# Three feed-forward groups moved into the T5 pair phase, a bf16 list of places, and an expert tail on three engines

## The edit

Three parts. (1) The three `first` calls for the first half of the tokens leave the choice phase; as `dense(0)`, `dense(1)` and `dense(2)` they stand in steps s = 16 and 17 of the pair phase on TensorE, and their ReLUs, half on ACT and half on DVE, in those engines' streams. Their hidden buffer lives across the two phases. (2) The list of places is multiplied in bf16: the token number is split into two parts that bf16 holds exactly, so `vals` has twice the columns, and `keep_list` adds the two results. `hots` and `vals` get buffers of their own. (3) In the tail SP loads the even tiles and ACT's queue the odd ones; ACT multiplies the first choice by its gate, DVE adds the gated second choice to `dst`, POOL adds the two.

```diff
@@ list_places
-        mm = pe.matmul(bank[:, 0:nb], k.hots[:, i, :], k.vals[:, i, 0:nb], start=(i == 0), stop=(i == 2 * NT - 1))
+        mm = pe.matmul(bank[:, 0:2 * nb], k.hots[:, i, :], k.vals[:, i, :, :].rearrange("p a b -> p (a b)"),
+                       start=(i == 0), stop=(i == 2 * NT - 1))
@@ plan_blocks
-    link(dve.tensor_tensor(vals, k.iota[:, 0:nb].unsqueeze(1).broadcast_to(full),
+    mine = k.passed[:, 0:2 * NT * nb].rearrange("p (i b) -> p i b", b=nb)
+    link(dve.tensor_tensor(mine, k.iota[:, 0:nb].unsqueeze(1).broadcast_to(full),
                            k.block[:].rearrange("p c t -> p (c t)").unsqueeze(2).broadcast_to(full), ALU.is_equal))
-    link(dve.tensor_tensor(vals, vals, k.home[:].rearrange("p c t -> p (c t)").unsqueeze(2).broadcast_to(full),
-                           ALU.mult))
+    for i in range(2):
+        link(dve.tensor_tensor(k.vals[:, :, i, :], mine,
+                               k.home[:, i].rearrange("p c t -> p (c t)").unsqueeze(2).broadcast_to(full), ALU.mult))
@@ keep_list
-    link(dve.tensor_scalar(choice, bank[:, 0:nb], 0.5, -0.75, ALU.mult, ALU.add))
-    link(dve.tensor_scalar(choice, choice, ROUND, None, ALU.add))
-    dve.tensor_scalar(k.token[:, 0:nb], choice, -ROUND, 0.0, ALU.add, ALU.max).then_inc(k.chosen, 1)
+    link(dve.tensor_copy(half, bank[:, 0:nb]))
+    link(dve.tensor_tensor(choice, bank[:, nb:2 * nb], half, ALU.add))
+    link(dve.tensor_scalar(half, choice, 0.5, -0.75, ALU.mult, ALU.add))
+    link(dve.tensor_scalar(half, half, ROUND, None, ALU.add))
+    dve.tensor_scalar(k.token[:, 0:nb], half, -ROUND, 0.0, ALU.add, ALU.max).then_inc(k.chosen, 1)
@@ expert_blocks_phase, SP
-            for t in range(NT):
+            for t in range(0, NT, 2):
                 sp.dma_start(k.gg[:, t, :, :].rearrange("p c d -> p (c d)"),
@@ expert_blocks_phase, POOL, ahead of its last dma_reset
+            for t in range(NT):
+                pool.wait_ge(k.half_sum, t + 1)
+                pool.wait_ge(k.summed, t + 1)
+                pool.tensor_tensor(dst[:, t, :], k.gg[:, t, 0, :], dst[:, t, :], ALU.add)
@@ expert_blocks_phase, ACT, at its end
+            for o in range(O_SLOTS):
+                act.wait_ge(k.back[o], 16 * len(range(o, nb, O_SLOTS)))
+            for t in range(1, NT, 2):
+                act.dma_start(k.gg[:, t, :, :].rearrange("p c d -> p (c d)"),
...
+            for t in range(NT):
+                act.wait_ge(k.row_in[t], 16)
+                act.activation(k.gg[:, t, 0, :], k.gg[:, t, 0, :], ACT.Copy, scale=k.gate[:, 0, t:t + 1]
+                               ).then_inc(k.half_sum, 1)
@@ expert_blocks_phase, DVE
-                for c in range(2):
-                    link(dve.scalar_tensor_tensor(dst[:, t, :], k.gg[:, t, c, :], k.gate[:, c, t:t + 1], dst[:, t, :],
-                                                  ALU.mult, ALU.add))
+                dve.scalar_tensor_tensor(dst[:, t, :], k.gg[:, t, 1, :], k.gate[:, 1, t:t + 1], dst[:, t, :],
+                                         ALU.mult, ALU.add).then_inc(k.summed, 1)
@@ t5_pair_phase, TensorE
+    dense_pairs = (pairs[0], pairs[0], pairs[1])
+            def dense(g):
+                pair, w, x = dense_pairs[g], b_layer.wi, k.xTs[:, :, 0:HALF]
+                for o in range(2):
+                    pe.matmul(pair[o][:], w[:, (2 * g + o) * P:(2 * g + o + 1) * P], x[:, 0, :], start=True, stop=False)
+                for o in range(2):
+                    mm = pe.matmul(pair[o][:], w[halves[o], FF + g * P:FF + (g + 1) * P], x[halves[o], 1, :],
+                                   start=False, stop=True)
+                mm.then_inc(k.l1_done, 1)
...
+                if s == units + 1:
+                    pe.wait_ge(k.relu_a, NT + 1)
+                    pe.wait_ge(k.relu_v, NT + 1)
+                    dense(1)
                 if 0 <= w < units:
                     pe.wait_ge(k.ctx_copied, w + 1)
...
                     mm.then_inc(k.projected, 1)
+                if s >= units:
+                    dense(0 if s == units else 2)
@@ t5_pair_phase, ACT: keep_dense(1) opens step 17, keep_dense(0) and (2) follow the second square of steps 16, 17
+            def keep_dense(g):
+                act.wait_ge(k.l1_done, NT + g + 1)
+                act.activation(k.hT[0][:, 2 * g, :], dense_pairs[g][0][:], ACT.Relu).then_inc(k.relu_a, 1)
@@ t5_pair_phase, DVE: keep_dense(1) opens step 17, keep_dense(0) and (2) follow norm(w, 1) of steps 16, 17
+            def keep_dense(g):
+                dve.wait_ge(k.l1_done, NT + g + 1)
+                dve.tensor_scalar(k.hT[0][:, 2 * g + 1, :], dense_pairs[g][1][:], 0.0, None, ALU.max).then_inc(k.relu_v, 1)
@@ t5_choice_phase, TensorE
             def second(t):
-                pe.wait_ge(k.hid_step, (t // 4 + 1) * FC)
+                if t >= 4:
+                    pe.wait_ge(k.hid_step, FC)
...
-            for i in range(2, 2 * FC, 2):
-                first(i)
+            for m in range(2, FC, 2):
+                first(m)
@@ buffers
-            k.hots = flat[:, 0:2 * NT * P].rearrange("p (i q) -> p i q", q=P)
-            k.vals = flat[:, 2 * NT * P:2 * NT * (P + nb)].rearrange("p (i b) -> p i b", b=nb)
+            k.hots = tensor(stack, f"{name}_hots", [P, 2 * NT, P], BF16)
+            k.vals = tensor(stack, f"{name}_vals", [P, 2 * NT, 2, nb], BF16)
```

More of the change, by code:

```diff
@@ L121, in allocate @@
     k.place = sb("place", [P, 2, NT])
-    k.home = sb("home", [P, 2, NT])
+    k.home = sb("home", [P, 2, 2, NT])
     k.block = sb("block", [P, 2, NT])
     k.slot = sb("slot", [P, 2, NT])
-    k.listed = sb("listed", [P, 2, NB_MAX])
+    k.listed = sb("listed", [P, 3, NB_MAX])
     k.square = sb("square", [P, 256])
@@ L1121, in keep_list @@
 def keep_list(k, dve, link, nb, bank):
-    choice, none = k.listed[:, 0, 0:nb], k.listed[:, 1, 0:nb]
+    choice, half, none = (k.listed[:, i, 0:nb] for i in range(3))
     dve.wait_ge(k.tabled, 1)
-    link(dve.tensor_scalar(choice, bank[:, 0:nb], 0.5, -0.75, ALU.mult, ALU.add))
-    link(dve.tensor_scalar(choice, choice, ROUND, None, ALU.add))
-    dve.tensor_scalar(k.token[:, 0:nb], choice, -ROUND, 0.0, ALU.add, ALU.max).then_inc(k.chosen, 1)
-    link(dve.tensor_scalar(none, bank[:, 0:nb], 0.0, SKIP, ALU.is_equal, ALU.mult))
-    link(dve.scalar_tensor_tensor(k.dest[:, 0:nb], bank[:, 0:nb], -1.0, none, ALU.add, ALU.add))
+    link(dve.tensor_copy(half, bank[:, 0:nb]))
[3 more added lines that the diff above has]
+    dve.tensor_scalar(k.token[:, 0:nb], half, -ROUND, 0.0, ALU.add, ALU.max).then_inc(k.chosen, 1)
+    link(dve.tensor_scalar(none, choice, 0.0, SKIP, ALU.is_equal, ALU.mult))
+    link(dve.scalar_tensor_tensor(k.dest[:, 0:nb], choice, -1.0, none, ALU.add, ALU.add))
 def fetch_first(pool, k, nb, weights):
@@ L1911, in keep_context @@
                 ins.then_inc(k.ctx_copied, 1)
+            def keep_dense(g):
+                act.wait_ge(k.l1_done, NT + g + 1)
+                act.activation(k.hT[0][:, 2 * g, :], dense_pairs[g][0][:], ACT.Relu).then_inc(k.relu_a, 1)
             for s in range(units + 2):
                 u, a, w, n = s, s - 1, s - 2, s + 1
+                if s == units + 1:
+                    keep_dense(1)
                 if u < units:
@@ L1924, in _ @@
                     square(w, 1).then_inc(k.squared_second, 1)
+                if s >= units:
+                    keep_dense(0 if s == units else 2)
                 if u < units:
@@ L2087, in _, with first @@
         def _(pe):
-            def first(i):
-                n, m = i // FC, i % FC
-                cols = slice(n * HALF, (n + 1) * HALF)
-                if i >= 4:
-                    pe.wait_ge(k.hid_step, i - 2)
-                banks = [k.bank[(i + o) % 4][:] for o in range(2)]
+            def first(m):
+                cols = slice(HALF, TOK)
+                if m >= 4:
+                    pe.wait_ge(k.hid_step, m - 2)
+                banks = [k.bank[(m + o) % 4][:] for o in range(2)]
                 for o in range(2):
@@ L2120, in _ @@
         def _(act):
-            for i in range(2 * FC):
-                act.wait_ge(k.l1_done, i + 1)
-                act.activation(k.hT[i // FC][:, i % FC, :], k.bank[i % 4][:], ACT.Relu).then_inc(k.hid_step, 1)
+            for m in range(FC):
+                act.wait_ge(k.l1_done, m + 1)
+                act.activation(k.hT[1][:, m, :], k.bank[m % 4][:], ACT.Relu).then_inc(k.hid_step, 1)
             act.wait_ge(k.std_in, 1)
@@ L2306, in build @@
                 with stage() as sub:
-                    k.hT = [tensor(sub, f"t5_hidden{i}", [P, FC, HALF]) for i in range(2)]
+                    k.hT.append(tensor(sub, "t5_hidden1", [P, FC, HALF]))
                     block_buffers(sub, "t5", blocks_for(8))
@@ L2468, in lay_out @@
         a[name] = np.repeat(m[None], P, axis=0)
-    token = 2.0 * np.arange(TOK, dtype=np.float32).reshape(NT, P).T
-    a["home"] = np.stack([token + 1.0, token + 2.0], axis=1)
```

(3 more changed lines are left out.)

5 lines of the change are left out of this document (3 added, 2 removed).

## The program it belongs to

```python
for i in range(L):                                  # 4 layers
    nx = t5_layer_norm(h, ln1[i])
    ... attention ...; h = h + ctx @ attn_o[i]
    nx = t5_layer_norm(h, ln2[i])
    y = relu(nx @ ffn_wi[i]) @ ffn_wo[i]            # 192 -> 768 -> 192
    if i in (1, 3):
        y = y + moe_ffn(nx, gate_w, w1, w2)         # top 2 of 8 experts per token
    h = h + y
```

## Baseline

| | us |
|---|---|
| median of 3 runs (lowest to highest) | 1698.43 (1698.11 to 1702.36) |
| the profiled execution's own time | 1692.17 |
| its span, first to last instruction | 1690.4 |
| TensorE matmuls busy | 1397.1 (83%) |
| DVE busy | 635.3 (38%) |
| POOL busy | 490.0 (29%) |
| ACT busy | 466.9 (28%) |
| mean granted clock of TensorE | 0.872 |

### One profiled run, no edit

One profiled execution on the slowest core, in us unless ns is written; L12 is line 12 of the kernel. 1 busy time (PEld: TensorE's weight loads), 2 busy tenths in 40 slices (PEclk: granted clock), 3 DMA queues, 4 the chain that ended last, 5 costly groups with the idle time before them and its releaser, 6 DMA issues. The chain is left out here.

```text
span 1690.4 us, 35669 instructions
## 1 busy us (share of the span) xinstructions
PE 1397.1 (83%) x14522; PEld 1100.6 (65%) x14522; DVE 635.3 (38%) x1663; ACT 466.9 (28%) x1236; POOL 490.0 (29%) x626
## 2 busy tenths in 40 slices
PE   6377854999997999499999899928749995876998
PEld 6164433788884899388877489914539994453656
DVE  2544663433334122243333322154451113453434
ACT  0430151434442112143344211104203331421121
POOL 0010173322232166232232136503215661330000
PEclk9687965999998899799999899959559997956999
DMA  4010202000001343300000334220033453010000
GB/s 129 0 29 13 75 15 88 4 3 2 9 11 68 120 145 120 129 2 2 3 11 13 119 101 166 92 65 4 27 125 118 153 183 125 3 59 0 29 28 19
DMA packets 40117, 101.73 MB, mean 60 GB/s; under 512 B 15856, under 2 KB 26228, under 8 KB 34864
## 3 DMA queue, kind: packets, MB, share of 16 engines
q0 software_dynamic: 18480, 58.56, 10.1%
q1 hardware_dynamic: 21472, 40.87, 7.7%
HBM read 137.95 MB, written 11.50 MB: 88 GB/s over the span
## 5 line engine op out<-in xcount | busy, mean ns | idle before, releaser
L1257 PE MATMUL bank<-t_ew,t_hg 128*128 128x192 f32 x552 | 97.2, 327 | 0.0
L1257 PEld LDWEIGHTS bank<-t_ew,t_hg 128*128 128x128 f32 x552 | 88.7, 190 | 0.2
L1495 DVE SCALAR_TENSOR_TENSOR h<-bank,cw,h 128x192 f32<-128x192 f32 x128 | 53.5, 418 | 88.4 <-PE bank L1418 71.7
L1289 ACT ACTIVATE t_hg<-bank 128x384 f32<-128x384 f32 x92 | 40.1, 488 | 167.9 <-PE bank L1245 167.9
L337 PE MATMUL bank<-ident,rows 128*96 128x128 f32 x96 | 21.9, 422 | 71.6 <-DVE rows L320 71.6
L1285 ACT ACTIVATE l_hg<-bank,l_ew 128x128 f32<-128x128 f32 x186 | 51.5, 375 | 96.8 <-PE bank L1245 96.8
L1815 PE MATMUL bank<-t_wo,t_ctx 128*128 128x192 f32 x384 | 74.9, 348 | 0.7 <-ACT t_ctx L1909 0.6
L2040 POOL TENSOR_SCALAR t_rstd<-t_ssq 128x1 f32<-128x1 f32 x64 | 12.2, 190 | 217.3 <-ACT t_junk L1892 217.2
L1241 PE MATMUL bank<-t_xgT,t_ew 128*128 128x128 f32 x552 | 71.7, 281 | 2.8 <-DVE t_xgT L1311 2.8
L1241 PEld LDWEIGHTS bank<-t_xgT,t_ew 128*128 128x128 f32 x552 | 69.3, 196 | 4.1 <-DVE t_xgT L1311 4.1
L1153 POOL DMA_INDIRECT t_ew<-in_t_moe,source x46 | 47.5, 1032 | 82.0 <-DVE t_og L1320 53.1
(11 more groups left out here) (343 smaller groups left out, 3088.3 us busy)
## 6 DMA issues: line engine op xcount, KB each, us to landing
t_qkv<-in_t_wqkv SPq DMA_DIRECT2D x9, 576.0 KB
t_wo<-in_t_wo SPq DMA_DIRECT2D x8, 576.0 KB
w<-in_l_w SPq DMA_DIRECT2D x8, 576.0 KB, 4.4
wA<-in_t_wqkv SPq DMA_DIRECT2D x2, 1728.0 KB
patches<-in_patches SPq DMA_DIRECT2D x8, 384.0 KB, 8.9
rows_in<-rows SPq DMA_DIRECT2D x24, 128.0 KB, 1.7
t_gg<-rows_out SPq DMA_DIRECT2D x16, 192.0 KB, 3.8
t_wi<-in_t_wi SPq DMA_DIRECT2D x3, 576.0 KB
```

The costliest lines, as they stand in the source:

```text
L1257: mm = pe.matmul(k.bank[6 + b % 2][:, 0:DIM], k.hg[b % 2][:, m, :], w[:, SPLIT + m * DIM:SPLIT + (m + 1) * DIM], start=(m == 0), stop=(m = ...
L1289: ins = act.activation(k.hg[b % 2][:, o:FC:2, :], hidden(b, o)[:, 0:FC // 2 * P].rearrange("p (m q) -> p m q", q=P), func)
L1495: ins = dve.scalar_tensor_tensor(out, src, k.cw[:, tile, bass.ds(col, 1)], out, ALU.mult, ALU.add)
```

## On the chip

The edit saved 1.1% of the run time.

The changed kernel takes 1680.05 us (median of four runs, 1677.79 to 1681.56) against 1698.27 (four runs of the kernel before, 1697.83 to 1702.36): ratio 0.9886, 95% interval 0.9856 to 0.9917, or 18.2 us less. The profiled execution took 1679.46 us (span 1677.7, mean granted clock 0.877). TensorE is busy 83% as before, 1385.0 us.

A forecast was written before the change was run, and what follows sets the result against it. TensorE's queue was taken to bound the kernel, in the choice phase with VectorE's chain next. Two passes -15.8, router -2.5 and tails +2.7 gave -15.6 us: from 1698.43 to 1683, range 1673 to 1690.

The forecast's parts named there:

- The start of `second`: Choice phase: with three groups and the float32 list gone, the path goes through VectorE; `second` starts 8.8 us earlier (8.0 to 10.0).
- `second`: Choice phase, second product: the clock falls after the idle wait here too, charged +0.3 us a pass (-1.7 to +3.4).
- Rival (c): Choice phase: idle wait and thinly fed list drop the clock, `second` runs all low; +13.8 us a pass, 1711; chance 0.04.
- Pair phase: Last two pair steps: three added groups mostly hidden or repaid by a higher clock; +0.6 us a pass (0 to +7.1).
- Rival (b): Last pair step: the clock stays low, about +7 us instead of +0.6 in each pass, 1696; chance 0.10.
- The gathers of the choice phase: Choice phase: row gathers issued by about 552.5 land behind the experts' weights; `second`, running to about 564, hides them by some 6 us.
- Router: 16-expert router: the list ends 0.1 to 0.3 us after the last one-hot instead of 4.1; -2.5 us (-0.5 to -2.8).
- rival (d): Router: the shorter list gains nothing because the weights' gathers close that phase; 1685 us; chance 0.07.
- Tail: Three tails: additions split between VectorE and POOL, taken not to overlap; +0.9 us each, +2.7 in all.
- So I take them as serial: Tail: POOL's and VectorE's additions run one after the other, eight times (0.42 + 0.594) = 8.1 us.
- The lower bound: Tail: POOL and VectorE overlap fully, ending at 694.7 instead of 696.70, -2.0 us each.
- Rival (a): Tail: the engines overlap, -6.0 us instead of +2.7 for the three tails, so 1674; chance 0.24.

## Looking back

### Why the prediction came out as it did

The prediction said 1683 us, and 1680.05 was measured. Its sum was -15.6; the touched stages gave -17.8. The terms:

- **The start of `second`**: 8.8 us earlier said, 8.5 and 8.1 measured. Term by term in the first pass: 1.45 of phase change, 4.59 for the first group (4.2 said), 0.39, then 7.07 of planning with the second multiplication (7.05 said), 3.23 of one-hots, 0.10 for what the list still needed (0.25 said). The view that bore it was the earlier trace rows: the time came from VectorE's chain, not from the 12.5 us that TensorE lost. The first group, taken at 4.2, is not steady: it takes 3.1 to 4.6 us in the profiles that have the groups in the pair phase, by when the clock falls in it. The bf16 writes of the one-hots cost nothing, as said: 3.23 us both times.
- **`second`**: +0.3 said, +1.2 and +1.1 measured, inside the bounds. The clock did fall, as said, and for longer than before (5.8 us of `second`, where it was 3.4); with the wait filled and the list short (`second` ahead of the list) it stays up. Rival (c), the whole of `second` at the low clock, is not seen: it was back by 554.
- **Pair phase**: +0.6 said, 0.0 and +0.3 measured. The mechanism held in each step: the first group in the wait, the clock at 1.00, the projection in 2.22 us. Rival (b), the clock staying low, was priced at about 7 us a pass. A group outside its cover costs as much (6 to 7), but by another path: the moved group, a wait for its banks and the products before it pay, not the projection.
- **The gathers of the choice phase** are hidden, as said: the last is issued at 553.21, the DMA engines are idle by 559, and `second` ends at 566.6.
- **Router**: -2.5 said, -1.8 measured. Counted from the last logits copy, its last gather is issued 2.7 us earlier, but from that issue to the next phase it now takes 13.3 us instead of 12.4: part of rival (d), rows that wait behind weights: the DMA engines are full until 1239, and the last gather lands behind that.
- **Tail**: +0.9 each said, -1.0, -0.9 and -0.2 measured. This is the step that failed: "So I take them as serial". It rested on one meeting of two instructions in the earlier trace rows, whose sum of durations happened to fit, and which holds the longest of the eight instructions of both lines in the earlier trace rows; a meeting in which both are stretched looks like two in sequence when only its start and end are read. From VectorE's first operation to POOL's last the prediction took 8.1 us; 6.3, 6.8 and 6.5 came. The lower bound, with full overlap (-2.0), wasn't reached either: the first tile lands 0.5 to 0.9 us later with two issuers, and POOL's additions are stretched where they meet VectorE's. Counted from SP's first issue the last addition ends only 0.4, 0.5 and 0.1 us earlier than before; the rest of what the tails gain lies behind it, in the change of phase, and what makes it is open.

The Trainium skill (SBUF — State Buffer, section Who interferes with whom) says that such a pair of instructions contends, and calls the shared port an exclusive lock. That they contend this case shows (0.42 to 0.75 us, 0.58 to 0.74). That one waits for the whole of the other it doesn't show: 7.8 us of work apart is done in 6.3 to 6.5 side by side, with one issuing engine.

Rival (a), overlap, was nearer to the mechanism, but gave -6.0 for the three tails where -2.1 came.

On the second queue the Trainium skill (DMA: Bandwidth & Descriptors, section Issuing engines are not separate DMA queues) says that issuing from several engines saves the issuing time only. The trace agrees: 3.65 us of issuing become 1.8, and the tail gets no shorter by it.

The errors cancelled in part: choice phase and router came out 3.4 us worse than said (1.0, 1.7 and 0.7), pair phase and tails 5.6 us better (0.9 and 4.8). The sum was right to 2.2 us by luck, and not because each term was. That the touched stages come within 0.4 us of the medians is luck too, as the expert phases differ by more between executions of the same kernel.

### What to carry to other kernels

Read the engine that waits in a stage, not only the one that is busy: removing 12.5 us from TensorE's queue was worth what VectorE's chain allowed. Work put into a wait pays twice where the clock falls after that wait, and work taken out of a queue can leave a new wait in which it falls; look for independent work to put there, as the first blocks of `second`. And don't conclude from one meeting of two instructions whether two engines overlap: hold one back, and of what the stage then loses tell the lost overlap from the time in which neither engine works.

### What the chip showed beside that

- Stops of TensorE of 1.3 to 1.9 us in the expert phases, with VectorE and ScalarE resuming together: none and four in the two profiles on the first chip, eight to eleven in each of the eleven on the three others, whatever the kernel. The cause is open.
- The start of a T5 expert phase takes 9.5 us to the first block's result where the clock is at 1.00, and 10.8 to 12.2 where it is partly at 0.50; it was low in all six profiled passes with the old choice phase and in eleven of the twenty with one or both parts of the change there.
- The float32 list depends on the clock in which it runs: 3.75 us for sixteen products behind six groups, 5.86 behind a wait in the choice phase; with bf16 parts and twice the columns 0.57 when nothing paces it.
- Two engines that issue the same eight loads make the first tile land later (2.9 to 3.2 us after its issue, against 2.3 to 2.4 with one).
